# Attention with one maxima tile at a time, sums and spreads in the PSUM rings, and layer norms run block by block

### Which function is being tuned?

```python
# layer 0: 16 heads of 16, with masks;  layer 1: 8 heads of 32;  layer 2 (the third layer): 16 heads of 64
e = jnp.einsum('bhmd,bhnd->bhmn', Q, K)
a = jax.nn.softmax(e, axis=-1)
O = jnp.einsum('bhmn,bhnd->bhmd', a, V)

# the layer norms, eight of which go through layer_norm (three of them with g and b of layer 1)
m = x.mean(-1, keepdims=True)
v = jnp.mean((x - m) ** 2, axis=-1, keepdims=True)
y = (x - m) / jnp.sqrt(v + 1e-05) * g + b
```

### Which lines change?

The maxima tiles are issued one after each score tile, and one more after each piece of the values, in place of one, two, two and one in a turn. No bank is set aside any longer for spreading sums over partitions, nor for the sums of layer 2: spreads take a place in the ring of the maxima, and the sums one in the ring of the scores. The rings become 4 and 3 banks in layer 0, 3 and 3 in layer 2, and stay 3 and 3 in layer 1. In layer 0 the reciprocals become one operation of 512 columns behind the second turn; before, they were four operations behind the maxima. In layer 2 GpSimd adds all four heads. Layer norm goes through its stages block by block, two blocks in flight, in pieces of 128 tokens for the variance and the spread, and the gain moves from VectorE to ScalarE.

```diff
-    POOL_HEADS = 3
-    SPREAD = 7
-    PV = 8 - taken - (1 if spreads else 0)
-    SUM = SPREAD if beside else PV + pv_banks
-    SMAX, SMAX_N = 0, PV // 2
+    PV = 8 - taken
+    SUM = PV + pv_banks
+    SMAX, SMAX_N = 0, (PV + 1) // 2
     ST, ST_N = SMAX_N, PV - SMAX_N
-    PER_TILE = (1, 2, 2, 1)
-    RECIPS = 4
+    RECIPS = 1 if spreads == 1 else 4
+    SPREAD_AFTER = {0: {}, 1: {0: 1}, 2: {0: 7, 1: 9}}[spreads]
+    TILES_A_TURN = HG + len({3, *PIECES})
...
-            accumulate(pool, s, kt, slice(0, POOL_HEADS), acc_pool)
+            accumulate(pool, s, kt)
...
                         for j in range(HG):
                             scores(s, kt, j)
+                            next_one = maximum_tile(s, next_one, ahead)
                             if j in PIECES and kt:
                                 values(s, kt - 1, PIECES[j])
...
                             if j == 3 and s and kt == 1 and beside:
                                 sum_up(s - 1)
+                            if j in PIECES or j == 3:
+                                next_one = maximum_tile(s, next_one, ahead)
                             if j == 3 and s and kt in spread_at:
                                 spread_sums(s - 1, spread_at[kt])
-                            for _ in range(PER_TILE[j]):
-                                if next_one < ahead:
-                                    scores_for_max(pe, s + 1, s, *divmod(next_one, KC), smax_done, smax_ready)
-                                    next_one += 1
...
-                INVERT_AT = [(20 if beside else MAXIMA) + 4 * n for n in range(RECIPS)]
-                SCALE_AT = [(46 if beside else MAXIMA + 4 * RECIPS) + 12 * p for p in range(pv_banks)]
-                ADD_AT = [6 * kt + 8 for kt in range(1, KT)] if beside else []
+                AFTER_SPREAD = [TILES_A_TURN * (kt + 1) - 1 for kt in SPREAD_AFTER.values()]
+                if spreads == 1:
+                    INVERT_AT, SCALE_AT = AFTER_SPREAD, [AFTER_SPREAD[0] + 1]
+                elif wide:
+                    INVERT_AT, SCALE_AT = [20 + 4 * n for n in range(RECIPS)], AFTER_SPREAD
+                else:
+                    INVERT_AT, SCALE_AT = [MAXIMA + 4 * n for n in range(RECIPS)], [MAXIMA + 4 * RECIPS]
```

The layer norm, on TensorE and VectorE:

```diff
+    def variance(self, pe, C, sems, b):
...
+        for c in range(DC):
+            for j in range(TW // P):
+                last = pe.matmul(C.ps[32 * j:32 * j + 32, self.VAR + b % 2, 0:P], C.mean_w[:, 0:32],
+                                 self.sq[:, b % 2, c, j * P:(j + 1) * P], start=c == 0, stop=c == DC - 1)
...
+        for j in range(TW // P):
+            last = pe.matmul(C.ps[:, self.SPREAD + b % 2, j * P:(j + 1) * P], C.pick_block[:, j, :], self.rstd[:, b % 2, :],
+                             start=j == 0, stop=j == TW // P - 1, skip_group_check=True)
...
+                N.center(dve, C, sems, 0)
+                N.center(dve, C, sems, 1)
                 for b in range(TB):
+                    N.invert(dve, sems, b)
+                    if b + 2 < TB:
+                        N.center(dve, C, sems, b + 2)
+                    if b:
+                        N.scale(dve, C, sems, b - 1)
+                N.scale(dve, C, sems, TB - 1)
```

More of the change, by code:

```diff
@@ L138, in _, with __init__, cols, both @@
                                fill=1.0, base=0, pattern=[[-32, TB], [0, P]], channel_multiplier=1).then_inc(built, 1)
+class BlockNorm:
+    SEMS = ("mean_ready", "centered", "squared", "var_ready", "std_ready", "rstd_ready", "spread", "scaled", "shifted")
+    MEAN, VAR, SPREAD = 0, 2, 4
+    def __init__(self, nc, held, src, dst, gain=None, shift=None):
+        self.src, self.dst, self.gain, self.shift = src, dst, gain, shift
+        self.sq = tile(nc, held, "ln_sq", [P, 2, DC, TW])
+        self.std = tile(nc, held, "ln_std", [P, 2, P])
+        self.rstd = tile(nc, held, "ln_rstd", [P, 2, P])
+    def cols(self, b):
+        return slice(b * TW, (b + 1) * TW)
+    def both(self, t):
+        return t.rearrange("p (c t) -> p c t", c=1).to_broadcast([P, DC, TW])
+    def mean(self, pe, C, sems, b):
+        mean_ready, centered, *_ = sems
+        if b >= 2:
+            pe.wait_ge(centered, b - 1)
+        for c in range(DC):
+            last = pe.matmul(C.bank(self.MEAN + b % 2), C.mean_w[:, :], self.src[:, c, self.cols(b)],
+                             start=c == 0, stop=c == DC - 1)
+        last.then_inc(mean_ready, 1)
+    def variance(self, pe, C, sems, b):
+        _, _, squared, var_ready, std_ready, *_ = sems
+        pe.wait_ge(squared, b + 1)
+        if b >= 2:
+            pe.wait_ge(std_ready, b - 1)
+        for c in range(DC):
+            for j in range(TW // P):
+                last = pe.matmul(C.ps[32 * j:32 * j + 32, self.VAR + b % 2, 0:P], C.mean_w[:, 0:32],
+                                 self.sq[:, b % 2, c, j * P:(j + 1) * P], start=c == 0, stop=c == DC - 1)
+        last.then_inc(var_ready, 1)
+    def spread_out(self, pe, C, sems, b):
+        rstd_ready, spread, scaled = sems[5:8]
+        pe.wait_ge(rstd_ready, b + 1)
+        if b >= 2:
+            pe.wait_ge(scaled, b - 1)
+        for j in range(TW // P):
+            last = pe.matmul(C.ps[:, self.SPREAD + b % 2, j * P:(j + 1) * P], C.pick_block[:, j, :], self.rstd[:, b % 2, :],
+                             start=j == 0, stop=j == TW // P - 1, skip_group_check=True)
+        last.then_inc(spread, 1)
+    def center(self, dve, C, sems, b):
+        mean_ready, centered, *_ = sems
+        dve.wait_ge(mean_ready, b + 1)
+        dve.tensor_tensor(self.dst[:, :, self.cols(b)], self.src[:, :, self.cols(b)],
+                          self.both(C.bank(self.MEAN + b % 2)), ALU.subtract).then_inc(centered, 1)
+    def invert(self, dve, sems, b):
+        std_ready, rstd_ready, spread = sems[4:7]
+        dve.wait_ge(std_ready, b + 1)
+        if b >= 2:
+            dve.wait_ge(spread, b - 1)
+        dve.reciprocal(self.rstd[:, b % 2, :], self.std[:, b % 2, :]).then_inc(rstd_ready, 1)
+    def scale(self, dve, C, sems, b):
+        centered, squared, spread, scaled = sems[1], sems[2], sems[6], sems[7]
+        x = self.dst[:, :, self.cols(b)]
+        dve.wait_ge(centered, b + 1)
+        dve.wait_ge(squared, b + 1)
+        dve.wait_ge(spread, b + 1)
+        dve.tensor_tensor(x, x, self.both(C.bank(self.SPREAD + b % 2)), ALU.mult).then_inc(scaled, 1)
+    def square(self, act, sems, b):
+        _, centered, squared, var_ready, *_ = sems
+        act.wait_ge(centered, b + 1)
+        if b >= 2:
+            act.wait_ge(var_ready, b - 1)
+        act.activation(self.sq[:, b % 2, :, :], self.dst[:, :, self.cols(b)], ACT.Square).then_inc(squared, 1)
+    def root(self, act, C, sems, b):
+        var_ready, std_ready, rstd_ready = sems[3:6]
+        act.wait_ge(var_ready, b + 1)
+        if b >= 2:
+            act.wait_ge(rstd_ready, b - 1)
+        act.activation(self.std[:, b % 2, :], C.ps[:, self.VAR + b % 2, 0:P], ACT.Sqrt, bias=C.eps[:, :]).then_inc(std_ready, 1)
+    def apply_gain(self, act, sems, b):
+        scaled, shifted = sems[7:9]
+        act.wait_ge(scaled, b + 1)
+        for c in range(DC):
+            x = self.dst[:, c, self.cols(b)]
+            act.activation(x, x, ACT.Identity, scale=self.gain[:, c:c + 1], bias=self.shift[:, c:c + 1]).then_inc(shifted, 1)
@@ L141, in layer_norm @@
 def layer_norm(nc, C, src, dst, gain=None, shift=None, loads=()):
     with ExitStack() as held:
[L145 to L151, removed]
+        N = BlockNorm(nc, held, src, dst, gain, shift)
@@ L153, in layer_norm @@
+        with phase(nc, "weights_in", *BlockNorm.SEMS) as (block, weights_in, *sems):
             if loads:
@@ L161, in _ @@
             def _(pe):
+                N.mean(pe, C, sems, 0)
+                N.mean(pe, C, sems, 1)
                 for b in range(TB):
[L163 to L176, removed]
+                    N.variance(pe, C, sems, b)
+                    if b + 2 < TB:
+                        N.mean(pe, C, sems, b + 2)
+                    if b:
+                        N.spread_out(pe, C, sems, b - 1)
+                N.spread_out(pe, C, sems, TB - 1)
@@ L200, in _ @@
+                    if b + 2 < TB:
+                        N.center(dve, C, sems, b + 2)
+                    if b:
+                        N.scale(dve, C, sems, b - 1)
+                N.scale(dve, C, sems, TB - 1)
             @block.scalar
             def _(act):
+                N.square(act, sems, 0)
+                N.square(act, sems, 1)
                 for b in range(TB):
-                    act.wait_ge(centered, b + 1)
-                    t = slice(b * TW, (b + 1) * TW)
-                    act.activation(sq[:, :, t], dst[:, :, t], ACT.Square).then_inc(squared, 1)
@@ L206, in _ @@
-                act.wait_ge(var_ready, 1)
-                act.activation(std[:, :], C.bank(VAR), ACT.Sqrt, bias=C.eps[:, :]).then_inc(std_ready, 1)
+                    N.root(act, C, sems, b)
+                    if b + 2 < TB:
```

(130 more changed lines are left out.)

7 lines of the change are left out of this document (3 added, 4 removed).

### What did one profiled run look like?

How to read it: one execution, slowest core, us unless ns; L and a number is a source line. 1 busy time by engine, 2 the same in 40 slices (tenths; PEclk the granted TensorE clock), 3 DMA queues, 4 the chain that set the end, 5 groups by cost and what they waited for, 6 DMA issues and landing times. The chain is left out here.

```text
span 5569.5 us, 69605 instructions
## 1 busy us (share of the span) xinstructions
PE 4462.3 (80%) x25718; PEld 1816.0 (33%) x25730; DVE 3676.7 (66%) x5304; ACT 2187.3 (39%) x3298; POOL 1734.6 (31%) x1087
## 2 busy tenths in 40 slices
PE   5898996647999878778999899988993777667775
PEld 2232332213222337322222222224442444344442
DVE  6887887665776140346777577733234999899995
ACT  1676774202566212434555455521112333233331
POOL 0000000110000000004565456630003888788882
PEclk7999998868899989988999899988996888787777
DMA  3111010002100003241020202021014000000000
GB/s 124 26 28 29 12 28 24 0 13 63 27 11 12 17 4 121 103 134 42 20 50 20 50 20 50 20 76 39 0 53 89 9 9 9 6 8 9 9 6 20
DMA packets 198897, 193.42 MB, mean 35 GB/s; under 512 B 66603, under 2 KB 170475, under 8 KB 197944
## 3 DMA queue, kind: packets, MB, share of 16 engines
q1 hardware_dynamic: 198584, 189.25, 12.9%
HBM read 122.71 MB, written 59.89 MB: 33 GB/s over the span
## 5 line engine op out<-in xcount | busy, mean ns | idle before, releaser
L1100 ACT ACTIVATE a2e_st<-ps,fp_cols 128x512 f32<-128x512 f32 (+1 forms) x832 | 546.6, 685 | 555.0 <-PE ps L977 554.9
L791 DVE TENSOR_REDUCE a2mx_part<-ps 128x1 f32<-128x512 f32 x1088 | 580.9, 569 | 237.6 <-PE ps L773 235.0
L909 POOL TENSOR_TENSOR a2acc<-a2acc,a2e_st 128x1536 f32<-128x1536 f32 (+1 forms) x176 | 618.9, 3517 | 327.1 <-ACT a2e_st L1100 324.9
L2137 ACT ACTIVATE e_heads<-ps 128x1024 f32<-128x1024 f32 (+1 forms) x416 | 403.0, 1020 | 778.4 <-PE ps L2093 778.4
L2190 POOL TENSOR_TENSOR sum_a<-e_heads 128x1024 f32<-128x1024 f32 (+1 forms) x208 | 489.2, 2352 | 613.4 <-ACT e_heads L2137 612.4
L2194 POOL TENSOR_TENSOR sum_a<-sum_a 128x512 f32<-128x512 f32 (+5 forms) x624 | 508.9, 816 | 48.9
L2082 PE MATMUL ps<-q_heads,k_heads 96*128 96x128 bf16 (+1 forms) x3328 | 309.8, 251 | 257.7 <-ACT e_heads L2137 171.4
L977 PE MATMUL ps<-a2q_st,a2k_st 128*128 128x512 f16 (+3 forms) x1664 | 494.3, 383 | 14.5 <-issue 9.6
L791 DVE TENSOR_REDUCE a0mx_part<-ps 128x1 f32<-128x512 f32 (+1 forms) x816 | 429.0, 566 | 94.8 <-PE ps L773 88.1
L2173 DVE TENSOR_TENSOR e_heads<-e_heads,ps 128x2048 f32<-128x2048 f32 (+1 forms) x208 | 475.6, 2287 | 7.2
L1002 PE MATMUL ps<-a2e_st,a2v_st 128*64 128x512 f32 (+1 forms) x1664 | 450.2, 620 | 0.0
(11 more groups left out here) (367 smaller groups left out, 6573.1 us busy)
## 6 DMA issues: line engine op xcount, KB each, us to landing
w<-in_L_ffn_w SPq DMA_DIRECT2D x16, 1024.0 KB, 7.4
a2q_st<-scr_q SPq DMA_DIRECT2D x54, 256.0 KB, 4.8
a2k_st<-scr_k SPq DMA_DIRECT2D x15, 800.5 KB, 11.9
a2v_st<-scr_v SPq DMA_DIRECT2D x5, 1664.0 KB, 17.8
scr_k<-k_part SPq DMA_DIRECT2D x32, 256.0 KB, 2.4
scr_q<-q_part SPq DMA_DIRECT2D x32, 256.0 KB, 2.4
scr_o<-a2on SPq DMA_DIRECT2D x32, 256.0 KB, 2.2
attended<-scr_o SPq DMA_DIRECT2D x4, 2048.0 KB, 20.1
```

The lines of the kernel that those rows point to most:

```text
L791: last = dve.tensor_reduce(to, src, AX.X, ALU.max)
L909: eng.tensor_tensor(a, first, e_st[0:kw, t % E_SLOTS, heads_, :], ALU.add).then_inc(mine, 1)
L1100: last = act.activation(to, src, ACT.Exp, scale=exp_scale[0:kw, :])
L2137: act.activation(e_st[0:kw, u % E_SLOTS, HP * half:HP * half + HP, :], half_unit(u, half), ACT.Exp).then_inc(exp_done, 1)
```

### How long did it take before?

| | |
|---|---|
| median of 3 runs | 5571.57 us (5570.72 to 5572.89) |
| profiled execution: its own time, its span | 5571.33 us, 5569.5 us |
| busy: TensorE, VectorE, ScalarE, GpSimd | 80%, 66%, 39%, 31% |
| attention of layer 0: first and last value matmul | 163 to 900 us |
| in 700 to 840 us (layer 0), of 140 us: PE, DVE, ACT | 131.30, 120.19, 106.30 us |
| in 1540 to 1680 us (layer 1), of 140 us: PE, DVE, ACT | 138.72, 103.52, 89.35 us |
| attention of layer 2: first exponential, last value matmul | 2530 to 3683 us, 16 steps |
| in 2800 to 2940 us (layer 2), of 140 us: PE, DVE, ACT, POOL | 135.07, 100.73, 70.54, 83.48 us |
| granted TensorE clock in these three stretches | 1.00 of full speed |
| one layer norm with gain, first matmul to last operation | 1852.82 to 1879.10 us |
| in it: last squares end, root starts; reciprocal; spreads start, last scaling ends | 1862.3, 1864.33; 1865.05 to 1868.40; 1868.46, 1876.46 us |

### What did the forecast say?

The prediction took TensorE to set layer 2's pace, with short waits for VectorE to free maxima banks. Gains of 43 us in layer 2, 5 in layer 0 and 20 in the layer norms made 68 us: 5504 us, between 5445 and 5560.

### Did it help?

Faster: a run takes 1.7% less time than it did.

The kernel after takes 5472.99 us (median of 4 runs, 5472.18 to 5476.88) against 5571.15 us before (median of 4 runs): a ratio of 0.9826, 95% interval 0.9809 to 0.9843, 98 us less. The traced execution spans 5470.5 us.

What follows compares the result with a forecast made beforehand.

Steps and rivals of the forecast that it cites:

- layer 2: Layer 2's attention: about 0.25 us back in each of 10.7 turns of 16 steps, 43 us.
- I expect only part of the 1.27 us that the maxima add to a turn back: Layer 2's turns with maxima: TensorE's work stays, so about 0.25 us a turn comes back.
- the adds: Layer 2: VectorE's adds, 995 ns in each turn, were said to hold up the ring of maxima banks.
- four thirds: Layer 2: GpSimd's add grows from 3.49 to 4.65 us and still fits a turn of 5.1 us.
- layer 1: Layer 1's attention: same banks and TensorE busy for 99% of the time, so no gain.
- layer 0: Layer 0's attention: another maxima bank and even spacing, less the moved reciprocals and scaling, a gain of 5 us.
- the ring against a reciprocal in its way: Layer 0: bank and spacing fill part of VectorE's 20 us idle in 140; 3.4 us of reciprocals block the ring.
- the layer norms: Eight layer norms: overlapped blocks hide most of root, reciprocal and gain; 3 us each, 20 us over eight.
- the slower side: GpSimd's adds over 5.4 us set layer 2's turns, layer 0's reciprocals stall TensorE: about 5620 us; chance of slower 0.09.

### Why was the prediction right, and where its sizes were off?

**The main cause.** Layer 2 gave 81 of the 98 us. TensorE, which issues in order, waited there for a free maxima bank (one that VectorE had emptied): there were two banks, and tiles were issued in pairs. In the kernel before, maxima tiles started late by 4.45 us a step; in the kernel after none did, and the step was 4.65 us shorter. Either remedy, the third bank or the even spacing, takes nearly all of that wait away alone. A step took 70.4 us before; 65.7 us with three banks and pairs, 66.1 us with two banks and even spacing, 65.7 us with both. Even spacing alone, put into the kernel before, made layer 2 64.6 us shorter and the whole kernel 65 us faster. The third bank alone brought the 12.1 us of the 64 tiles ahead of the first step, where there are no scores to space them with: with two banks this stage took 51.5 us in either order, with three 39.4.

**Direction and cause named, size too small: layer 2.** The forecast was 43 us, as a quarter of a microsecond in each turn with maxima, and the stage gave 81. The step that failed is "I expect only part of the 1.27 us that the maxima add to a turn back": a turn with maxima fell by 0.40 us, from 5.39 to 4.99, not 0.25, which is 68 us over 10.7 turns of 16 steps, and the first tiles' 12 us were not in the sum at all. The estimate leaned on the small idle times printed ahead of TensorE's matmuls (34 us in 980 for the maxima tiles, 2.5 us a step, where the late starts add up to 4.45). They understate the wait, since the record of the matmul before covers part of it: a printed wait of 0.32 us was a gap of 0.51 us between starts where 0.04 us are needed. The list of waits shows more of it, in the weight loads of the maxima tiles: first in layer 2 of the kernel before (2660 to 3640 us), then after (2610 to 3540 us).

```profile
PEld ps L773 <- DVE a2mx_part L791: 305.6, 487, 0.8
```

```profile
PEld ps L879 <- DVE a2mx_part L897: 221.1, 273, 0.8
```

Columns are total us, times and the longest. In the kernel after, 221 us of such waits remain though no maxima tile starts late: a load that waits beneath a running matmul costs nothing there. So the total of this list is no measure of the loss either; only the starts of the matmuls are.

**Wrong in its reason: the adds.** The forecast said that VectorE's adds, about 1 us in each turn, "stand in that ring's way". They did not. With the fourth head added by VectorE again, the rest of the change kept, the step stayed at 65.7 us and the kernel was 8 us faster (5464.94 us, layer 2 shorter by 9.3); with GpSimd's adds alone in the kernel before, the step stayed at 70.4 us and the kernel was 8 us slower (5577.70 us against 5569.68). GpSimd's add did come out at four thirds, 4.52 us for the 4.65 forecast, and fitted the turns. What it costs lies at the starts and ends of the two loops: their first steps took 68.5 and 68.4 us, and 66.0 and 66.8 with VectorE's help; at the end of the first loop the copy of the sums ended 7.9 us behind the last exponential, and 5.8 us with VectorE's help. The Trainium skill's GPSIMD Engine Reference, Engine selection, sends elementwise work on a tile to VectorE and calls GpSimd about twice as slow for two inputs; here a column took GpSimd 2.2 ns (4518 ns for 2048) and VectorE 1.3 ns beside an idle GpSimd (0.68 us for 512), so GpSimd was 1.7 times as slow. This part of the change was a loss.

**Wrong: layer 1, "the same banks and a TensorE busy for 99% of the time: nothing".** It gave 8.7 us, all from the spacing: with the pairs put back it stood at 454.9 us again. A busy share of 99% was no bound, since the records of successive matmuls overlap (0.38 us long, 0.22 us from start to start) and cover waits: over four steps before (1520 to 1730 us) the maxima tiles started late by 1.26 us a step, after by 0.1, and the step fell from 52.6 to 51.5 us. The Trainium skill's Perfetto Trace Analysis, Identifying the Most-Contended Engine, says that matmul busy time is not a good measure of how near the engine is to its limit, and points to the share of peak work and to the weight loads' busy share instead. The trace agrees: in the 140 us of layer 1 where the matmuls were busy for 99%, the weight loads were busy for 33.65 us, 24%, and the stage still gave 8.7 us.

**Mis-sized on both sides: layer 0.** Forecast a gain of 5 us, measured 1.3 us of loss. The two terms were named, the ring against a reciprocal in its way, but only their net was guessed, and each is nine times that. With the spread, the reciprocal and the scaling moved behind the maxima, layer 0 takes 741.9 us against 788.9 after and 787.6 before (the whole kernel 5425.74 us): the new ring is worth 46 us there, and their place behind the second turn costs 47. VectorE stood idle for 4.9 us behind a step's maxima, where they fit, and has no such time among the maxima: the 3.36 us stop the ring, the ring stops TensorE, and 47 us over 14 steps are 3.4 us each. Even spacing alone, with three banks, gave layer 0 nothing (787.9 us). The one reciprocal in place of four isn't what gives the 46 us, as it took as long as the four together (3.36 and 3.37 us). The fourth bank is: four turns in the middle of a step's maxima, where neither kernel has a reciprocal, took 13.74 us evenly spaced with three banks (VectorE busy for 12.30 of them) and 12.02 us with four (busy for 11.96), 0.43 us less a turn. With four banks VectorE works through these turns almost without a pause, and so a reciprocal among them costs its full length. With four banks the spacing counts as well: with the pairs put back layer 0 took 800.3 us, 11.4 us more than after.

**Right in size, with a different ending: the layer norms.** Forecast 20 us over eight, at 3 us each, which would be 24; over their own spans they gave 19, 2.4 each (three of them counted together with what lies between). Those without gain, 22.7 to 24.6 us before, took 20.0 to 23.1 us. Two with gain, both 26.3 us before, took 26.0 and 24.6. In them ScalarE does the gain ahead of the next block's root, and VectorE's reciprocal waits for that. On the timeline of the first:

```profile
1852.21 1.52 ACT L231 ACTIVATE hT<-hT,ln_vectors 128x512 f32<-128x512 f32 x2
1853.64 0.35 ACT L224 ACTIVATE ln_std<-ps,eps 128x128 f32<-128x128 f32 x1
1854.02 0.95 DVE L202 RECIPROCAL ln_rstd<-ln_std 128x128 f32<-128x128 f32 x1 [1.84 <-ACT ln_std L224]
1855.02 2.08 PE L187 MATMUL ps<-ln_rstd,pick_block 128*128 128x128 f32 x8 [2.18 <-DVE ln_rstd L202]
```

Against the 19 us stand 10 us lost behind the norms. In every traced kernel with the new norm the unchanged code from layer 2's feed-forward norm to the last norm took 1717 to 1720 us, and 1710 us in every one with the old. 3.3 us of it are plain: that norm's block also loads weights, the last of which land about when they did before (23.6 us behind the norm's first matmul before, 24.1 after), so the router's first matmul started 25.3 us behind the norm's first after the change and 24.8 before it, though the norm itself ended 2.7 us sooner. The router's 64 matmuls then took 13.79 us at a granted clock of 0.50 of full speed (1.2 GHz), behind a wait of 6.7 us, against 12.32 us at 0.56, a stretch that mixes 1.2 and 2.4 GHz, behind 3.7 us. The other 5 us lie scattered over the third layer's rest and the last attention, and no run isolated them, so their cause stays open.

**The sum.** 81 + 9 + 19 less 1 and less 10 is 98 us; forecast 43 + 5 + 20. The measured 5473 us lies in the range. That layer 1's gain and the loss behind the norms, neither of them in the forecast, all but cancel is luck; and the slower side, GpSimd over 5.4 us an add, never came near.

### What carries over to other kernels?

When one in-order engine feeds two consumers through rings, space the ring's tiles evenly among its other work before buying another bank: that reordering alone was worth 65 us here, two thirds of the whole change. Where the consumer's own work fills the turn, as in layer 0, spacing alone gave nothing, and a further bank 46 us. Judge TensorE's slack by the starts of successive matmuls, not by its busy share. Put a long operation of the ring's consumer (3.4 us here) where the ring is at rest, and try each part of a bundled change by itself: here one part cost 8 us and the placing of another 47, beneath a total that was a clear gain.

### What did the hardware show that was not expected?

- The reciprocal on VectorE took 3.36 us for 128x512, 6.6 ns a column, against 0.69 us for a scaling of the same shape; four pieces of 128 columns took 3.37 us as well, so cutting it saves nothing but lets other work between.
- In the norm that took 26.0 us, the spread's eight matmuls of 128 columns took 1.05 and 1.16 us in the first two blocks, at a granted clock of 1.00 of full speed (2.4 GHz), and 2.08 us in the third and fourth, at 0.50 (1.2 GHz), behind TensorE waits of 2.18 and 1.79 us.
- With VectorE adding one head, an add that began while GpSimd was at work on its own took 2.93 us (at 2689.1 us, GpSimd's from 2688.0 to 2691.5 us), and one beside an idle GpSimd 0.68 us (at 2686.3 us). GpSimd's four-head adds, with VectorE's adds gone, all stayed within 4495 to 4537 ns. In the kernel with VectorE adding one head, 88 of the 103 VectorE adds that began during a GpSimd add ended 0.55 to 0.56 us behind its end, whether they took 0.81 us or 2.93; the other 15 began in its last 0.01 us and took 0.69. So these VectorE adds waited for GpSimd's to end. In the kernel before, where VectorE's adds took 995 ns in the mean, 88 of 102 did so.
